# Graph layer kernel: the stage that reads the node table and the stage of the target rows made into one

**Profile.** How to read it: one execution, slowest core, us unless ns; L and a number is a source line. 1 busy time by engine, 2 the same in 40 slices (tenths; PEclk the granted TensorE clock), 3 DMA queues, 4 the chain that set the end, 5 groups by cost and what they waited for, 6 DMA issues and landing times. The chain is left out here.

```text
span 1470.7 us, 26698 instructions
## 1 busy us (share of the span) xinstructions
PE 1030.8 (70%) x6419; PEld 853.1 (58%) x6419; DVE 1086.5 (74%) x4664; ACT 712.3 (48%) x1631; POOL 1019.1 (69%) x1011
## 2 busy tenths in 40 slices
PE   1366566654776767655636332999999999999991
PEld 1244445443665656555635331787878787878780
DVE  5999999998888888549787782457566666666662
ACT  0276777774776776522312211345444444444442
POOL 0777777751777777777777774557777777777735
PEclk9987877786667777567767765999999999999996
DMA  2467777773665565468867645344545444444411
GB/s 63 120 216 232 239 229 227 235 230 112 206 207 183 191 202 184 141 201 256 225 191 205 189 123 152 96 135 121 144 122 144 127 139 131 137 132 134 133 59 31
DMA packets 257843, 240.66 MB, mean 164 GB/s; under 512 B 57427, under 2 KB 188336, under 8 KB 257759
## 3 DMA queue, kind: packets, MB, share of 16 engines
q1 hardware_dynamic: 225759, 189.97, 41.4%
q0 software_dynamic: 32000, 49.69, 13.0%
HBM read 151.22 MB, written 91.33 MB: 165 GB/s over the span
## 5 line engine op out<-in xcount | busy, mean ns | idle before, releaser
L1343 POOL DMA_INDIRECT room<-in_x_dram,idx_src x200 | 214.5, 1073 | 100.4 <-issue 57.0
L1343 POOL DMA_INDIRECT tabs<-node_tab,idx_src x200 | 209.2, 1046 | 101.0 <-issue 60.7
L902 PE MATMUL bank<-ident,room 128*128 128x128 f32 x792 | 151.2, 337 | 182.0 <-ACT room L772 134.5
L1400 POOL DMA_INDIRECT out_dram<-room,idx_out x200 | 203.1, 1015 | 90.8 <-issue 62.3
L1343 POOL DMA_INDIRECT room<-x_tab,idx_x x200 | 195.1, 975 | 92.1 <-issue 64.8
L1343 POOL DMA_INDIRECT room<-in_x_dram,idx_dst x200 | 194.7, 973 | 61.7 <-issue 57.6
L902 PEld LDWEIGHTS bank<-ident,room 128*128 128x128 f32 x792 | 109.0, 170 | 211.6 <-issue 148.9
L772 ACT ACTIVATE room<-room,shift_n,rstd_n 128x128 f32<-128x128 f32 x392 | 156.1, 480 | 149.3 <-DVE shift_n L488 147.3
L698 DVE SCALAR_TENSOR_TENSOR room<-room,bank 128x128 f32<-128x128 f32 x200 | 69.5, 348 | 173.1 <-PE bank L1087 152.5
L951 PEld LDWEIGHTS bank<-wux,room 128*128 128x128 f32 x784 | 164.3, 290 | 12.3
L951 PE MATMUL bank<-wux,room 128*128 128x128 f32 x784 | 157.7, 369 | 0.0
(11 more groups left out here) (237 smaller groups left out, 2683.3 us busy)
## 6 DMA issues: line engine op xcount, KB each, us to landing
x_tab<-room SPq DMA_DIRECT2D x147, 256.0 KB, 3.0
room<-src_feat SPq DMA_DIRECT2D x100, 256.0 KB, 3.8
room<-key_rows SPq DMA_DIRECT2D x100, 256.0 KB, 4.1
room<-in_x_dram SPq DMA_DIRECT2D x97, 256.0 KB, 3.9
out_dram<-room SPq DMA_DIRECT2D x97, 256.0 KB
src_feat<-room SPq DMA_DIRECT2D x50, 256.0 KB, 3.3
room<-x_tab SPq DMA_DIRECT2D x50, 256.0 KB, 3.0
room<-first_rows SPq DMA_DIRECT2D x50, 256.0 KB, 4.5
```

What stands on the lines that cost most here:

```text
L902: return nc.tensor.transpose(dest, src_, ident[0:parts, 0:parts])
L1343: nc.gpsimd.indirect_dma_start(dest, None, table, bass.IndirectOffsetOnAxis(ap=idx[:, at:at + 1], axis=0)).then_inc(s_done, 16)
L1400: nc.gpsimd.indirect_dma_start(out[:, :], bass.IndirectOffsetOnAxis(ap=idx_out[:, at:at + 1], axis=0), dout[:, g % NOUT, t, :], None, boun ...
```

**Old kernel.**

| what | value |
|---|---|
| time, median of 3 | 1473.6 us (1472.86 to 1474.72) |
| profiled execution | 1472.41 us, its span 1470.7 us |
| busy: TensorE / VectorE / ScalarE / GpSimd | 1030.8 / 1086.5 / 712.3 / 1019.1 us |
| mean granted TensorE clock | 0.829 of full speed |
| DMA | 240.66 MB, mean 164 GB/s |
| share of the span on the last chain: TensorE, GpSimd, VectorE | 36%, 2%, 1% |

**Computes.**

```python
deg = maximum(segment_sum(ones, dst), 1.0);  norm = deg ** -0.5
agg = segment_sum(x[src] * norm[src], dst) * norm
x   = layernorm(x + tanh(agg @ W.T + b))                       # x1 below
m_in = concatenate([x[src], x[dst], edge_attr])
m    = (silu(m_in @ w1 + b1) @ w2 + b2) * sigmoid(m_in @ wg + bg)
agg  = segment_sum(m, dst) / deg
x    = layernorm(x + silu(concatenate([x, agg]) @ wu + bu))
```

**Change tried.** Stages A and B become one. The histogram is built first, all 200 source gathers run ahead of everything else on GpSimd's queue, and the 49 node pairs are spread by a fixed schedule (`started`) over 9 steps of nodes alone (two pairs start ahead of them) and the 50 steps of edges. Each of the 50 steps takes one group of edges: 4 gathers of the table, 4 gathers of target rows, the selection, the sums, the residual and the norm. Runs that cross tiles are handled by a forward carry on VectorE (`carry_b`), in place of the parts that stage A summed; the rows at the end of a run that is not settled in its tile are put right in stage D (`turned_d`, on VectorE, in place of a ScalarE copy). One norm batch a step serves the edges and both norms of the nodes, and ScalarE scales all of their rows.

```diff
+        NX, NH, NT = 6, 6, 4
+        NXS, NXD, NKEY, NTAB, NAT = 5, 7, 3, 4, 3
+        GH = G
+        EARLY = 33
+        E0 = 9
+        NS = G + E0 + 3
...
+        started = {-1: [0, 1]}
+        due, k_ = 0, 2
+        for s_ in range(NS):
+            rate = 64 if s_ < E0 else 0 if s_ >= G + E0 - 2 else 53
+            due += rate
+            n_ = min(due // 64, PAIRS - k_)
+            due -= 64 * (due // 64)
+            started[s_] = list(range(k_, k_ + n_))
+            k_ += n_
+        assert k_ == PAIRS and max(len(a) for a in started.values()) <= 2
+
+        def pairs_of(s, back):
+            return started.get(s - back, [])
+
+        def batch_of(s):
+            e = s - E0 - 3
+            return 0 <= e < G, pairs_of(s, 1), pairs_of(s, 3)
...
+            v.wait_ge(s_pe0, 1)
+            ckey = cols[:, QK, :]
+            nc.vector.tensor_copy(idx_src[:, :], bank[1][:, 0:T])
+            link(nc.vector.tensor_copy(ckey, bank[0][:, 0:T]))
+            mark["src"] = prep.used
...
+            for g in range(6, G):
+                hot(g)
...
+            def first_sum(k):
+                v.wait_ge(sN_x[k % NX], 32 * (k // NX + 1))
+                nc.vector.tensor_tensor(nx[k % NX], nx[k % NX], plain_h[:, :].unsqueeze(1).to_broadcast([P, PT, D]),
+                                        ALU.add).then_inc(sN["z1"], 1)
...
+            def second_sum(k):
+                v.wait_ge(sN["h"], 2 * (k + 1))
+                nc.vector.tensor_tensor(nh[k % NH], nx[k % NX], nh[k % NH], ALU.add).then_inc(sN["z2"], 1)
...
+
+            def edge_weights(g):
+                u = g % NTAB
+                v.wait_ge(sB_tab[u], 64 * (g // NTAB + 1))
+                nc.vector.tensor_copy(idx_x1[:, g * GT:(g + 1) * GT], tabs[:, u, :, 1])
+                nc.vector.tensor_tensor(weight0[0:K, g * GT:(g + 1) * GT], tabs[0:K, u, :, 0],
+                                        rdst[0:K, g * GT:(g + 1) * GT], ALU.mult).then_inc(sB["w"], 1)
+
...
+            def carry_b(g, t):
+                at = g * GT + t
+                if t == 0:
+                    v.wait_ge(sB["A"], g + 1)
+                    v.wait_ge(sB_first[g % NKEY], 16 * (g // NKEY + 1))
+                    if g >= NAT:
+                        v.wait_ge(sB["O"], g - NAT + 1)
+                if at == 0:
+                    before_it = 0.0
+                else:
+                    v.wait_ge(sB["Aev"], at)
+                    column = ((t - 1) % GT) * P + K - 1
+                    before_it = baT[:, (at - 1) // GT % NAT, column:column + 1]
+                nc.vector.scalar_tensor_tensor(baT[:, g % NAT, t * P:(t + 1) * P], bfirst[:, g % NKEY, t * P:(t + 1) * P], before_it,
+                                               bank[4 + 2 * (g % 2)][:, t * P:(t + 1) * P], ALU.mult, ALU.add).then_inc(sB["Aev"], 1)
+
+            def residual_b(g):
+                v.wait_ge(sB_xd[g % NXD], 64 * (g // NXD + 1))
+                v.wait_ge(sB["h"], g + 1)
+                nc.vector.tensor_tensor(bxd[:, g % NXD, :, :], bxd[:, g % NXD, :, :], bh[:, g % 2, :, :], ALU.add).then_inc(sB["z"], 1)
...
+            def norm_batch_b(s, beside):
+                edges, firsts, seconds = batch_of(s)
+                lo = 0 if edges else FIRST if firsts else SECOND
+                hi = SECOND + PT * len(seconds) if seconds else FIRST + PT * len(firsts) if firsts else GT
+                b, q = batch_no[s], batch_no[s] % 3
+                rstd, st, tmp = rstd_b[q][:, lo:hi], st_b[:, lo:hi, :], tmp_b
+                v.wait_ge(s_stat, stats_done[0])
...
+                        v.wait_ge(sN["out"], seconds_[-1] + 1)
+                inv_sqrt(chain, rstd, var_b[:, lo:hi], mhalf_b[:, lo:hi], tmp[:, 0, lo:hi], beside, 4)
+                if edges:
+                    g = s - E0 - 3
+                    chain.link(nc.vector.tensor_tensor(rstd_b[q][:, 0:GT], rstd_b[q][:, 0:GT], settled[:, g * GT:(g + 1) * GT],
+                                                       ALU.mult), beside, 14)
+                else:
+                    beside(14)
+                nc.vector.scalar_tensor_tensor(shift_b[q][:, lo:hi], mean_b[:, lo:hi], -1.0, rstd, ALU.mult, ALU.mult).then_inc(s_norm, 1)
+
+            def step_b(s):
+                g = s - E0
+                now, late = pairs_of(s, 0), pairs_of(s, 2)
+
+                def beside(i):
+                    if i == 0 and late:
+                        second_sum(late[0])
+                    if 1 <= i <= GT and 0 <= g - 1 < G:
+                        carry_b(g - 1, i - 1)
+                    if i == 5 and 0 <= g - 2 < G:
+                        residual_b(g - 2)
+                    if i == 6 and now:
+                        first_sum(now[0])
+                    if 7 <= i < 7 + PT and late:
+                        second_stat(late[0], 0, i - 7)
+
+                if s in batch_no:
+                    norm_batch_b(s, beside)
+                else:
+                    for i in range(15):
+                        beside(i)
+                if 0 <= g - 2 < G:
+                    statistics_b(g - 2)
+                for a, k in enumerate(now):
+                    if a:
+                        first_sum(k)
+                    for t in range(PT):
+                        first_stat(k, a, t)
+                for k in late[1:]:
+                    second_sum(k)
+                    for t in range(PT):
+                        second_stat(k, 1, t)
+                if 0 <= g < G:
+                    edge_weights(g)
+                    select_b(g)
+
+            for s in range(NS):
+                step_b(s)
+
+            v.wait_ge(s_ends_pe, 1)
...
+            def turned_d(g):
+                v.wait_ge(sC["T"], g + 1)
+                v.wait_ge(sD_last[g % CKEY], 16 * (g // CKEY + 1))
+                if g >= NDT:
+                    v.wait_ge(sD["O"], g - NDT + 1)
+                for t in range(GT):
+                    at = g * GT + t
+                    ins = nc.vector.scalar_tensor_tensor(cdT[:, g % NDT, t * P:(t + 1) * P], dlast[:, g % CKEY, t * P:(t + 1) * P],
+                                                         run_end[:, at:at + 1], bank[1][:, t * P:(t + 1) * P], ALU.mult, ALU.add)
+                ins.then_inc(sC["dT"], 1)
...
+            def first_norm(k, at, q):
+                for t in range(PT):
+                    c = FIRST + at * PT + t
+                    ins = nc.scalar.activation(nx[k % NX][:, t, :], nx[k % NX][:, t, :], ACT.Identity, bias=shift_b[q][:, c:c + 1],
+                                               scale=rstd_b[q][:, c:c + 1])
+                    if t % GT == GT - 1:
+                        ins.then_inc(sN["x1"], 1)
+
...
+            def hidden(k, w):
+                if w == 0 and k >= NH:
+                    act.wait_ge(sN_outst[k % NH], 32 * (k // NH))
+                act.wait_ge(sN["O"], 2 * k + w + 1)
+                nc.scalar.activation(nh[k % NH][:, w * GT:(w + 1) * GT, :].rearrange("p t d -> p (t d)"), bank[2 + w][:, :],
+                                     ACT.Silu).then_inc(sN["h"], 1)
...
+
+            def edge_norm(g, q):
+                for t in range(GT):
+                    ins = nc.scalar.activation(bxd[:, g % NXD, t, :], bxd[:, g % NXD, t, :], ACT.Identity, bias=shift_b[q][:, t:t + 1],
+                                               scale=rstd_b[q][:, t:t + 1])
...
+            for s in range(NS):
+                g = s - E0
+                edges, firsts, seconds = batch_of(s)
+                if 0 <= g - 1 < G:
+                    tanh_b(g - 1)
+                if s in batch_no:
+                    act.wait_ge(s_norm, batch_no[s] + 1)
+                    q = batch_no[s] % 3
+                for a, k in enumerate(firsts):
+                    first_norm(k, a, q)
+                if edges:
+                    edge_norm(g - 3, q)
+                for k in firsts:
...
+                        keep_turned(k, w)
+                for a, k in enumerate(seconds):
+                    second_norm(k, a, q)
+                for k in firsts:
+                    for w in range(2):
+                        hidden(k, w)
...
+            def sums_b(g):
+                pe.wait_ge(sB_xs[g % NXS], 16 * (g // NXS + 1))
+                pe.wait_ge(sB["S"], g + 1)
+                if g >= 2:
+                    pe.wait_ge(sB["Aev"], GT * (g - 1))
+                for t in range(GT):
+                    ins = mm(bank[4 + 2 * (g % 2)][:, tile_at(t)], bxs[:, g % NXS, t, :], bS[:, g % 2, t, :], start=t == 0, stop=t == GT - 1)
+                ins.then_inc(sB["A"], 1)
+
+            for s in range(NS):
+                g = s - E0
+                if 0 <= g - 1 < G:
+                    out_b(g - 1)
+                for k in pairs_of(s, 1):
+                    for w in range(2):
+                        turn_nodes(k, w)
+                for k in pairs_of(s, 1):
+                    for w in range(2):
+                        out_nodes(k, w)
+                if 0 <= g < G:
```

(261 more changed lines are left out.)

727 lines of the change are left out of this document (221 added, 506 removed).

**Predicted.** The prediction took a loop between VectorE and ScalarE as the bound: node steps to 310 us, edge steps (670 and 126 us) to 1105, tail to 1130, stage D 600, so 1730 us; 8 times in 10 between 1620 and 1800.

**After the run.** The edit cost 15.1% of the run time.

The changed kernel takes 1696.47 us (median of 4, 1695.59 to 1697.88) against 1474.16 us before: a ratio of 1.1505, 95% interval 1.1483 to 1.1526. It is 15% slower.

A forecast was written before the change was run, and what follows sets the result against it.

The forecast's parts named there:

- a loop in which VectorE's second sum waits for ScalarE's last Silu: Merged stage: VectorE's second sum waits for the Silu of the step before; 17.6 us in 38 of 50 edge steps.
- ScalarE's part: Merged step with a pair: 24 ScalarE instructions (norms, evictions, Silu) at 0.39 us each, 9.4 us.
- VectorE's part: Merged step with a pair: two sums, a residual, four carries and some 24 small instructions on VectorE, 8.2 us.
- The steps of nodes alone: Ahead of the edge steps: eight or nine node steps of the same loop, about 14 us each, to 310 us.
- The 50 edge steps: Merged stage: 38 steps with a pair at 17.6 us (670), 12 others at about 10.5 (126), to 1105 us.
- The gathers: GpSimd in the merged stage: 8 gathers a step, 10.2 us by load; done by 800 us, then waiting.
- The last stage: Stage D: bound by TensorE and left as it is, 600 us, after the tail ends at 1130 us.
- the 1440: Rival for the merged stage: Silu done, engines overlapped, 50 steps at 10.5 us, 1440 us; any faster result had chance 0.11.
- the 300: Start of the 50 edge steps in the 1440 us case, at about 300 us.

**Why the prediction was right, and what it did not see.**

**The cause.** The change is slower (1696.5 us against 1474.2) because its merged step holds two chains that go once around VectorE, ScalarE and TensorE and must close in every edge step that has a node pair. Both begin at VectorE's shifts. ScalarE then does the first norms, the edge norm and the evictions, and TensorE the node products; the one chain ends in the Silu that VectorE's second sum of the next step waits for, the other in TensorE's edge sums, queued behind the node products, that VectorE's carry of the next step waits for. VectorE must have both before it makes the next shifts. An edge step with a second sum took 17.1 us on average (39 of the 50), while no engine was busy more than 64% (400 to 800 us). With the second sum moved one step later and the edge sums moved ahead of the node products, at the same number of instructions, the kernel took 1444.2 us in place of 1696.5; so these two orders account for 252 us, all of the 222 us that the change lost and 30 us more. Each of the two alone gave little: 73 us for the second sum, 11 us for the edge sums.

**The direction and the size.** The forecast was 1730 us, from a loop in which VectorE's second sum waits for ScalarE's last Silu, 17.6 us in 38 of 50 steps; 1696 us was measured, and 17.1 us in 39 of 50. The order of the code gave it: before, a whole step lay between a pair's first norm and its second sum; the change left none. VectorE's wait ahead of the second sum, 322 us after against 13 us before, shows that this is how the time went.

**The terms of the loop.** ScalarE's part was forecast as 24 instructions of 0.39 us, 9.4 us; from the shifts to the end of the second Silu it measured 10.5 (median): 9.8 us of work, and waits of some 0.2 us ahead of the first instruction and, in the step read above, 0.5 us for TensorE ahead of the last. VectorE's part was forecast as 8.2 us and measured 7.0 in a step that also starts a pair, 6.0 in the others. The errors are of about 1 us each and of opposite signs, so that the sum of 17.6 us comes so close to the measured 17.3 and 16.4 us is in part luck.

**What comes ahead of the last stage.** The steps of nodes alone were put at 14 us and took 15.3; they were to end at 310 us and ended at 313. The 50 edge steps were to take 795 us, 15.9 each, to 1105 us; they took 787 us, 15.7 each, to 1100. The gathers, which were to be done by 800 us and wait, were not: the last one of the merged stage started at 1062 us, since the table's gathers waited 271.5 us for the weights that VectorE makes in each step.

**The last stage** was held to be unchanged, and it was: 562.7 us before and 563.1 after, from its first matmul to the end. But its length was read wrong. The forecast let it start with a gather at 871 us and take 600 us; that gather still belongs to the stage ahead, and from the first gather of `x1` the last stage took 572 us before and 574 after. It was to start at 1130 us and started at 1122. These two, 26 and 8 us, are the whole difference between 1730 and 1696 us.

**What was missed: the second loop.** The prediction named only the Silu's wait, and let the time fall to 1440 us if the second sum found it done. That condition was not enough. With the second sum one step later, it waited no more (0.4 us in all), yet the kernel still took 1623.7 us, because the wait moved to the carry: 236.5 us there for the edge sums. With the edge sums ahead of the node products alone it took 1685.4 us. Only both together gave 1444.2 us. That this is 4 us from the 1440 is luck: the edge steps took 11.3 us and not 10.5, 42 us more over the 50, while the last stage took 26 us less than the 600 and the edge steps began some 20 us before the 300. The step that was incomplete is the list of what VectorE waits for: it was read to its first wait and not to the end of the step.

**Busy shares did not show it.** In the merged stage (400 to 800 us) VectorE was busy 63%, ScalarE 57%, TensorE 52% and GpSimd 49%, and the limit was none of them. The Trainium skill, Perfetto Trace Analysis, Optimization Strategy, says to look for the gaps on the engine in question and find the semaphore behind each; this trace agrees, since that is what led from VectorE's second sum, with its 322 us of waiting, to ScalarE's Silu. The same section of the Trainium skill says that a gap that repeats can mean too few buffers for the next tile; here it did not: with both edits and the same buffers that wait was 0.4 us.

**What to carry to other kernels.**

When stages are merged into one software pipeline, draw for every wait of a step what the awaited result itself waits for, and count the steps between the two; a result that starts from this step's last output and is wanted at the start of the next makes the step as long as the chain, whatever the load. Look for a second chain of the same length before mending the first: here the single mends gave 73 and 11 us, and both together 252. A queue is a dependency too: TensorE's edge sums needed nothing of the node products, and waited for them only because they stood behind them.

**What the runs showed of the hardware.**

TensorE's clock took part in the length of the loop. The node products of one group (8 records) took 1.91 us in a step of the change as made, where TensorE had waited 0.9 us for ScalarE right ahead of them, and 1.05 us in a step where the edge sums ran right before. Not every group behind the edge sums is so short: 47 of 78 took less than 1.1 us with the edge sums moved alone, against 1 of 78 in the change as made. The granted clock in the stretch from 400 to 600 us rose from 0.62 of full speed, between the two levels of 1.2 and 2.4 GHz, to 0.75 with both edits, when TensorE was busy 60% of the time and not 51%. The Trainium skill, TensorE: Matmul & The Clock Gate, Part 1, says that the clock has these two levels and falls when the engine has been idle; the two durations above agree with two levels, and no run here tried what makes the clock fall.

One gather of 128 rows held GpSimd 0.94 us, with 0.30 us of issue ahead of it, in the median of every run. The mean in the merged stage with both edits is longer, 1.07 us, because some gathers take up to twice as long, and that goes with VectorE's sums of 128x1024: in the kernel before, 46 of the 96 gathers that started while such a sum ran took over 1.5 us, and 1 of the 904 others. As a rule such a gather ends about 0.8 us after the sum, so that it takes the longer the earlier in the sum it starts. An example from the run with the second sum one step later: the sum ends at 720.55 us and the gather at 721.39.

```profile
719.33 1.22 DVE L417 TENSOR_TENSOR room<-room 128x1024 f32<-128x1024 f32 x1
719.41 1.98 POOL L1218 DMA_INDIRECT tabs<-node_tab,idx_src  x1 [0.30 <-issue]
...
721.69 0.94 POOL L1218 DMA_INDIRECT tabs<-node_tab,idx_src  x1 [0.30 <-issue]
```

No run moved such a sum away from the gathers, so the cause is read from the times alone.
